# Reciprocal roots of two layer norms by Newton steps on VectorE in one run, the first norm's statistics early, the second layer's scale once at the end

### What is the reference?

```python
xn = _layernorm(x, axis=-1)               # (x - mean) / sqrt(var + 1e-5)
s = _L0_attn_ref(xn, wq, wk, wv, wo)      # causal linear attention, 16 heads, rope
g = _silu(_L0_ffn_ref(xn, Wg, W1, W2, W3))        # 8 experts, top 2
x = x + s * g
xn = _layernorm(x, axis=-1)
s = _L1_attn_ref(xn, ...)                 # begins with xn * rsqrt(mean(xn * xn) + eps) * g1
g = _silu(_L1_ffn_ref(xn, ...))           # 160 experts, top 8, and a shared one
x = x + s * g
```

### What does the change do?

Both norms' roots are worked out on VectorE by a first guess from the bits of the float and three Newton steps (`root`). The first norm's statistics (`norm0a`) move from slot 48 to slot 2 and get buffers of their own; from batch 1 on their root is taken together with that of the second norm in `res_add`, on 8 columns. The second attention's scale is kept as `mean + eps` for each batch in `r1all`, and GpSimd takes the power of all 32 columns once, after the last batch's second norm.

```diff
-STEPS = {0: ["res_comb", "scatter0"], 1: ["res_silu"], 2: ["res_gate"], 3: ["res_add", "shift_w"], 6: ["res_norm"],
-         9: ["res_r1"], 11: ["xn1_T", "xn1T_copy"], ...
+STEPS = {0: ["res_comb", "scatter0"], 1: ["res_silu"], 2: ["norm0a", "res_gate"], 3: ["res_add", "shift_w"], 6: ["res_norm"],
+         11: ["xn1_T", "xn1T_copy"], ...
-         43: ["rot"], 44: ["table"], 48: ["norm0a"], 51: ["norm0b"], ...
+         43: ["rot"], 44: ["table"], 51: ["norm0b"], ...
...
 GpSimd:
-            def s_norm0a(t):
-                rsqrt(rs[:])
-            def s_res_add(t):
-                rsqrt(rs[:])
             def s_res_norm(t):
-                rsqrt(r1[:])
+                if isinstance(here[0], int) and here[0] == NB:
+                    pool.wait_ge(once["r1_in"], 1)
+                    r1f = r1all[:].rearrange("p b t -> p (b t)")
+                    nc.gpsimd.tensor_tensor(r1f, r1f, neg_half[:], ALU.pow).then_inc(once["r1_ready"], 1)
...
 VectorE:
-            def norm_ask(src):
+            def stats(src, sums, mean, var):
                 for t in range(T):
-                    link(nc.vector.bn_stats(st[:, t, :], src[:, t, :]))
+                    link(nc.vector.bn_stats(sums[:, t, :], src[:, t, :]))
                 join_alone()
                 for t in range(T):
-                    link(nc.vector.bn_aggr(mv[:, t, :], st[:, t, :]))
+                    link(nc.vector.bn_aggr(mean[:, t, :], sums[:, t, :]))
                 join()
-                ask(nc.vector.tensor_scalar(rs[:], mv[:, :, 1], LN_EPS, None, ALU.add))
+                link(nc.vector.tensor_scalar(var, mean[:, :, 1], LN_EPS, None, ALU.add))
+            def root(first, end):
+                v, h, y, z = (x[:, first:end] for x in (rs, rs_half, rs_y, rs_z))
+                join()
+                link(nc.vector.tensor_scalar(rs_bits[:, first:end], v.bitcast(I32), 1, None, ALU.arith_shift_right))
+                link(nc.vector.tensor_scalar(h, v, -0.5, None, ALU.mult))
+                join()
+                link(nc.vector.tensor_scalar(y.bitcast(I32), rs_bits[:, first:end], -1.0, 1597463007.0, ALU.mult, ALU.add))
+                for i in range(3):
+                    join()
+                    link(nc.vector.tensor_tensor(z, y, y, ALU.mult))
+                    join()
+                    link(nc.vector.tensor_tensor(z, z, h, ALU.mult))
+                    join()
+                    link(nc.vector.scalar_tensor_tensor(v if i == 2 else y, z, 1.5, y, ALU.add, ALU.mult))
-            def norm_take(src, dst, name):
-                take()
+            def norm_take(src, dst, mean, scale, name):
+                join()
...
             def s_norm0a(t):
                 dve.wait_ge(*seen.next("x_loaded", 16))
-                norm_ask(xs)
+                stats(xs, st0, mv0, rs[:, T:2 * T])
+                if isinstance(here[0], int) and here[0] < 1:
+                    root(T, 2 * T)
...
             def s_res_add(t):
...
-                norm_ask(x1n)
+                stats(x1n, st, mv, rs[:, 0:T])
+                root(0, 2 * T)
...
             def s_res_norm(t):
...
-                ask(nc.vector.tensor_scalar(r1[:], ms1[:], RMS_EPS, None, ALU.add))
-            def s_res_r1(t):
-                take()
-                link(nc.vector.tensor_copy(r1all[:, batch[0], :], r1[:]))
+                last = nc.vector.tensor_scalar(r1all[:, batch[0], :], ms1[:], RMS_EPS, None, ALU.add)
+                if isinstance(here[0], int) and here[0] == NB:
+                    last.then_inc(once["r1_in"], 1)
+                else:
+                    link(last)
...
             link(nc.vector.tensor_copy(hji[:], ej[:]))
+            dve.wait_ge(once["r1_ready"], 1)
             link(nc.vector.tensor_scalar(nr1all[:], r1all[:], -1.0, None, ALU.mult))
```

More of the change, by code:

```diff
@@ L63 @@
     places_ready=1, idx_ready=1,
-    rsq_in=3, rsq_ready=3,
     x_loaded=16, xr_loaded=16, x1_stored=16, xn1T_stored=16, scattered=8 * T * TOPK1, scattered_b=8 * T * TOPK1,
@@ L70 @@
 )
-LINKS = dict(dve_link=155)
+LINKS = dict(dve_link=169)
 class Seen:
@@ L140 @@
         ATTENTION.setdefault(at, []).append((name, t))
-STEPS = {0: ["res_comb", "scatter0"], 1: ["res_silu"], 2: ["res_gate"], 3: ["res_add", "shift_w"], 6: ["res_norm"],
-         9: ["res_r1"], 11: ["xn1_T", "xn1T_copy"], 12: ["router1", "scatter_c"], 13: ["probs1"], 14: ["place0d"],
+STEPS = {0: ["res_comb", "scatter0"], 1: ["res_silu"], 2: ["norm0a", "res_gate"], 3: ["res_add", "shift_w"], 6: ["res_norm"],
+         11: ["xn1_T", "xn1T_copy"], 12: ["router1", "scatter_c"], 13: ["probs1"], 14: ["place0d"],
          15: ["topk1a"], 18: ["topk1b"], 20: ["topk1c"], 21: ["rank"],
          22: ["place_a"], 25: ["place_b"], 27: ["place_c"], 31: ["place_d"], 35: ["place_e"], 39: ["place_f", "xn1_copy"], 40: ["scatter"],
-         43: ["rot"], 44: ["table"], 48: ["norm0a"], 51: ["norm0b"], 56: ["xn0_T"], 57: ["xn0T_copy"], 64: ["gather0"], 65: ["scatter_b"],
+         43: ["rot"], 44: ["table"], 51: ["norm0b"], 56: ["xn0_T"], 57: ["xn0T_copy"], 64: ["gather0"], 65: ["scatter_b"],
          66: ["router0", "exp0"], 70: ["topk0a"], 77: ["topk0b"], 86: ["rank0", "shift0"], 87: ["place0a"], 88: ["place0b"], 89: ["place0c"]}
-LAST_STEPS = {0: ["res_comb"], 1: ["res_silu"], 2: ["res_gate"], 3: ["res_add", "shift_w"], 6: ["res_norm"], 9: ["res_r1"],
+LAST_STEPS = {0: ["res_comb"], 1: ["res_silu"], 2: ["res_gate"], 3: ["res_add", "shift_w"], 6: ["res_norm"],
               11: ["xn1_T", "xn1T_copy"], 12: ["router1", "scatter_c"], 13: ["probs1", "topk1a"], 14: ["topk1b"], 15: ["topk1c"], 16: ["rank"],
@@ L156 @@
         table.setdefault(at, [])[:0] = names
-RES = {"res_comb", "res_silu", "res_gate", "res_add", "res_norm", "res_r1", "xn1_T", "xn1T_copy", "router1", "probs1",
+RES = {"res_comb", "res_silu", "res_gate", "res_add", "res_norm", "xn1_T", "xn1T_copy", "router1", "probs1",
        "topk1a", "topk1b", "topk1c", "rank", "place_a", "place_b", "place_c", "place_d", "place_e", "place_f", "table", "weights_a", "weights_b",
@@ L334, in build @@
         silu_table = keep("silu_table", [1, 1], BF16)
-        neg_half, pause, ppause = keep("neg_half", [P, H]), keep("pause", [P, 1]), keep("ppause", [P, 1])
+        neg_half, pause, ppause = keep("neg_half", [P, NB * T]), keep("pause", [P, 1]), keep("ppause", [P, 1])
         r1all, nr1all = keep("r1all", [P, NB, T]), keep("nr1all", [P, NB, T])
@@ L368, in build @@
         jcol = sb("jcol", [P, JB])
-        st, mv, rs = sb("st", [P, T, 6]), sb("mv", [P, T, 2]), sb("rs", [P, T])
+        st, mv, rs = sb("st", [P, T, 6]), sb("mv", [P, T, 2]), sb("rs", [P, 2 * T])
+        st0, mv0, rs_bits = sb("st0", [P, T, 6]), sb("mv0", [P, T, 2]), sb("rs_bits", [P, 2 * T], I32)
+        rs_half, rs_y, rs_z = (sb(n, [P, 2 * T]) for n in ("rs_half", "rs_y", "rs_z"))
         mx0, l0, e0, sm0 = sb("mx0", [P, T]), sb("l0", [P, T, E0]), sb("e0", [P, T, E0]), sb("sm0", [P, T])
@@ L375, in build @@
         xr, x1n, xn1Tn = sb("xr", [P, T, D]), sb("x1n", [P, T, D]), sb("xn1Tn", [P, L])
-        ms1, r1, s8 = sb("ms1", [P, T]), sb("r1", [P, T]), sb("s8", [P, T])
+        ms1, s8 = sb("ms1", [P, T]), sb("s8", [P, T])
         w8, terms = sb("w8", [P, T, TOPK1]), sb("terms", [P, TERMS, E1])
@@ L434, in build @@
         once = {n: ctx.enter_context(nc.semaphore(n)) for n in ("const_ready", "zero_ready", "coef_in", "coef_exp", "neg_ready",
-                                                                "tab_ready", "row_ps", "row_ready", "first_done")}
+                                                                "tab_ready", "row_ps", "row_ready", "first_done", "r1_in", "r1_ready")}
         r0 = {n: ctx.enter_context(nc.semaphore(n)) for n in STREAM0}
@@ L1330, in _ @@
             seen = Seen(sems)
-            def rsqrt(v, name="rsq"):
-                pool.wait_ge(*seen.next(name + "_in"))
-                nc.gpsimd.tensor_tensor(v, v, neg_half[:, 0:v.shape[1]], ALU.pow).then_inc(sem[name + "_ready"], 1)
             def waited(name):
@@ L1428, in _ @@
             pool.wait_ge(loaded["zeros7"], 32 * (NB - 2))
+            here[0] = NB
             others(SPAN0 * PAGES0, LAST_STEPS, {"res"})
@@ L1462, in join_alone @@
                 nc.vector.memset(pause[:], 0.0)
[L1464 to L1470, removed]
-            def norm_ask(src):
+            def stats(src, sums, mean, var):
                 for t in range(T):
-                    link(nc.vector.bn_stats(st[:, t, :], src[:, t, :]))
+                    link(nc.vector.bn_stats(sums[:, t, :], src[:, t, :]))
                 join_alone()
                 for t in range(T):
-                    link(nc.vector.bn_aggr(mv[:, t, :], st[:, t, :]))
+                    link(nc.vector.bn_aggr(mean[:, t, :], sums[:, t, :]))
                 join()
-                ask(nc.vector.tensor_scalar(rs[:], mv[:, :, 1], LN_EPS, None, ALU.add))
-            def norm_take(src, dst, name):
-                take()
```

(17 more changed lines are left out.)

### Where does the old version spend its time?

The page is one execution under the profiler, slowest core; times in us unless marked ns, Lnnn a source line. Parts: engine busy times, 40 slices in busy tenths (PEclk is TensorE's granted clock), DMA queues, the critical chain, the costliest instruction groups (busy, mean ns, idle before and its releaser), DMA issues.

```text
span 1679.8 us, 24772 instructions
## 1 busy us (share of the span) xinstructions
PE 1073.5 (64%) x7728; PEld 853.1 (51%) x7728; DVE 878.8 (52%) x2899; ACT 632.4 (38%) x1431; POOL 673.7 (40%) x750
## 2 busy tenths in 40 slices
PE   0877575565676566566575628379757777787741
PEld 0755445445555445445455416258636666666630
DVE  3344744645545645645645514406054964865784
ACT  0342232232232232232222206257456666566631
POOL 2122325325425335335324450610554545544535
PEclk9997977777777777777877857689878888898875
DMA  6974422532522532522522735466444554564532
GB/s 220 284 241 155 149 73 88 163 98 87 164 97 88 161 99 86 163 92 87 164 91 85 250 140 149 137 187 206 151 138 122 183 183 147 175 206 145 160 113 57
DMA packets 178784, 242.88 MB, mean 145 GB/s; under 512 B 20017, under 2 KB 110833, under 8 KB 178033
## 3 DMA queue, kind: packets, MB, share of 16 engines
q1 hardware_dynamic: 158192, 199.55, 37.0%
q0 software_dynamic: 20480, 41.98, 8.5%
HBM read 129.73 MB, written 111.74 MB: 144 GB/s over the span
## 4 chain that ended last, share of the span: by engine, by line
PE 27%; another core or an unknown queue 25%; DVE 19%; issue 13%; POOL 5%; ACT 5%; DMA 3%; SPq 0%; DVEq 0%; POOLq 0%; ACTq 0%
PE GY L903 3%; POOL rows L1392 3%; PE U L977 2%; DVE V L2038 2%; PE X L813 2%; PE V L823 2%; PE GY L1019 2%; PE X L793 2%; POOL y L1441 2%; PE B L1000 1%; PE B L998 1%; DVE prod L1952 1%; DVE prod L1967 1%; DVE kv L1956 1%
## 5 line engine op out<-in xcount | busy, mean ns | idle before, releaser
L1441 POOL DMA_INDIRECT y<-y_rows,idxy x256 | 254.5, 994 | 319.4 <-DMA y_rows<-ys 165.1
L1361 POOL DMA_INDIRECT rows<-xs,idx x256 | 251.2, 981 | 71.0 <-issue 69.1
L1341 POOL TENSOR_TENSOR ppause<-neg_half 128x1 f32<-128x1 f32 x80 | 16.4, 205 | 473.3 <-DVE idx L1817 168.8
L2038 DVE SCALAR_TENSOR_TENSOR V<-y,w8all,V 128x128 f32<-128x128 f32 x232 | 82.5, 356 | 169.5 <-remote 86.4
L1657 DVE TENSOR_TENSOR att<-X,causal 128x512 f32<-128x512 f32 x128 | 83.1, 686 | 131.6 <-PE X L793 68.8
L977 PE MATMUL U<-ident,xg 128*128 128x128 f32 x576 | 100.7, 302 | 51.9 <-ACT xT L1240 29.1
L977 PEld LDWEIGHTS U<-ident,xg 128*128 128x128 f32 x576 | 70.8, 153 | 79.7 <-issue 68.4
L1204 ACT ACTIVATE wd<-GY 128x384 f32<-128x384 f32 x120 | 58.8, 490 | 123.1 <-PE GY L903 88.1
L1240 ACT ACTIVATE xT<-U 128x512 f32<-128x512 f32 x144 | 86.2, 599 | 36.0 <-remote 25.2
L1000 PE MATMUL B<-wff,xT 128*128 x512 | 81.3, 309 | 27.5 <-issue 16.7
L1249 ACT ACTIVATE h<-B 128x256 f32<-128x256 f32 (+1 forms) x144 | 69.6, 483 | 76.0 <-remote 58.0
(11 more groups left out here) (325 smaller groups left out, 2626.0 us busy)
## 6 DMA issues: line engine op xcount, KB each, us to landing
xg<-rows SPq DMA_DIRECT2D x144, 256.0 KB
y_rows<-ys SPq DMA_DIRECT2D x144, 256.0 KB
wd<-in_w0e SPq DMA_DIRECT2D x56, 576.0 KB
rows<-zero SPq DMA_DIRECT2D x25, 1024.0 KB, 5.5
rows<-zero SPq DMA_DIRECT2D x4, 3072.0 KB
wd<-rows SPq DMA_DIRECT2D x8, 1024.0 KB, 7.0
y_rows<-wd SPq DMA_DIRECT2D x24, 256.0 KB
wd<-in_wd SPq DMA_DIRECT2D x1, 5120.0 KB
```

The source lines that it names most:

```text
L1361: pool.indirect_dma_start(rows, bass.IndirectOffsetOnAxis(ap=idx[:, t * 8 + k:t * 8 + k + 1], axis=0), xs1[:, t, :], None)\
L1441: pool.indirect_dma_start(y8[:, i % RG, k, :], None, y_d[0:groups * Q * P, :], bass.IndirectOffsetOnAxis(ap=idxy[:, b, t * 8 + k:t * 8 + k ...
L2038: ins = nc.vector.scalar_tensor_tensor(o, y[:, k, :], w, o, ALU.mult, ALU.add)
```

### How long did it take before?

| | |
|---|---|
| time, median of 3 runs | 1682.6 us (1669.88 to 1684.97) |
| the profiled execution | 1681.56 us, span 1679.8 us |
| PE busy | 1073.5 us (64%) |
| VectorE (DVE) busy | 878.8 us (52%), 2899 instructions |
| ScalarE (ACT) busy | 632.4 us (38%) |
| GpSimd (POOL) busy | 673.7 us (40%), 750 instructions |
| mean granted TensorE clock | 0.797 |

### What was expected?

It took the first layer's batches as bound by waits passing between engines, no engine full. Six batches at 4.9 us, less 4, gave 25 us; half counted made 1669 us, between 1650 and 1689.

### Did it help?

Run time went up by 1.9%.

The kernel became slower: 1714.71 us, median of 10 runs (1694.13 to 1728.26), against 1680.74 us, median of 10 runs (1669.88 to 1691.33) of the kernel before on the same chip. The ratio is 1.0186, with a 95% interval of 1.0142 to 1.0230. The ratios with an interval compare fast runs alone: a run over 1.5% above the fastest of its kernel counts as slow and is left out.

The account below looks back on a forecast made before the run.

Parts of the forecast that it names:

- its largest term: Middle of the batch, first norm: VectorE's wait of 3.84 us for GpSimd's root disappears.
- The second norm comes earlier by some 1.1 us in a batch: Head of a loop batch: 4.25 us to the normalisation, less 2.3 of steps and 0.8 of statistics, gives 1.1 us.
- The eleven steps: Dependent VectorE steps replacing GpSimd's roots, 0.20 us each, about 2.3 us for both norms together.
- The wait of 3.84 us in the middle of the batch disappears, and counts: At the first norm VectorE stands 3.84 us for GpSimd's late root; counted as gain in six batches.
- GpSimd begins its next scatters 3 to 4 us earlier: Without two pows in front of its next scatters, GpSimd begins them some 3 to 4 us earlier.
- The strongest way to the other side: Waits swallow the middle's gain, statistics and steps delay VectorE's page products: about 1692 us; slower by over 1% got 0.11.
- Half of the gain counted: Of 25 us only half expected, as much of a batch's middle stands on DMA waits of unknown release: 1669 us.
- 1.5 and 2.3 us: VectorE's added work per batch: 1.5 us of statistics ahead of the gate, 2.3 us of root steps.

Follow-up runs that it names:

- the run of the residual's half: Against the kernel after, the first norm's statistics return to slot 48 and its root to GpSimd, the residual's pows stay gone; median 1737.13 us, size not settled.

### Why was the prediction wrong?

The main cause: the two roots on GpSimd that the change removed from the head of each batch were a break between 8 and 16 indirect DMAs, and without the break 24 of them go out back to back. Signals of TensorE (the raising of a semaphore behind a matmul) that fall far into such a row reach the other engines late, mostly near its end. In the batch shown, the second layer's router was through TensorE by the records at 674.20 us, and VectorE had its products at 690.68, 1.66 us after the last of the 24 DMAs was issued (689.02). Before, it had them 0.03 us after the recorded end of the matmuls. Five batches waited 82.9 us in sum ahead of these products, where seven had waited 16.2 us; most of that is made up later in the batch, since another product had been held before. In the batch shown, counted from the residual's addition, the router's products came 15.4 us later (11.48 before, 26.83 after), the next product of TensorE that VectorE waits for only 7.0 us later (28.58 and 35.61), and the interval to the next batch's addition grew by 1.7 us; over all batches 25.1 us remain. With 4.22 us of idle work on GpSimd in the place of the pows the whole change took 0.9922 (0.9877 to 0.9967) of the time before, and with GpSimd waiting for the router before it scattered, 0.9904 (0.9864 to 0.9945), both on a second chip, against 1.0186 as it stood on the first.

That the change with a break comes out at the forecast's size (1669 of 1682.6 is 0.992) doesn't bear the forecast out: its largest term was worth nothing by itself, and where the gain of 0.8 to 1.0% comes from is not shown.

Point by point:

- *The second norm comes earlier by some 1.1 us in a batch.* Right on average, though unevenly. From the start of the mixing step at the head of the batch to the normalisation the kernel before took 9.22 us in the batch shown (643.94 to 653.16) and the kernel after 8.59 us (660.45 to 669.04), 0.63 us less. In the four batches of the loop the gain was 3.54, 0.67, 0.18 and 0.62 us, on average 1.25. The eleven steps took 2.26 us, against an estimate of 2.3.
- *The wait of 3.84 us in the middle of the batch disappears, and counts.* It disappeared and counted for nothing. This was the largest term of the sum, taken six times; in the kernel before only four batches had such a wait (3.10 to 3.84 us). With the first norm's statistics early and its root on VectorE, and the residual's pows kept, the ratio was 1.0000 (0.9959 to 1.0042). The traces show why. Here is the middle of the batch before, and then after: the last of 12 indirect DMAs, ScalarE's copy that TensorE's next page waits for, and after also the normalisation.

```profile
713.13 0.96 POOL L1361 DMA_INDIRECT rows<-xs,idx  x1 [0.30 <-issue]
...
715.71 0.60 ACT L1198 ACTIVATE wd<-ACC 128x512 f32<-128x512 f32 x1 [9.56 <-remote]
```

```profile
729.26 1.14 DVE L1489 TENSOR_SCALAR xn<-xs,mv,rs 128x128 f32<-128x128 f32 x4
...
732.64 0.96 POOL L1356 DMA_INDIRECT rows<-xs,idx  x1 [0.30 <-issue]
733.78 0.60 ACT L1199 ACTIVATE wd<-ACC 128x512 f32<-128x512 f32 x1 [8.12 <-remote]
```

  VectorE normalises earlier now, while the DMAs still run, but ScalarE's copy of TensorE's transposes (recorded at 707.24 to 707.84 before, 726.75 to 727.35 after) still waits until the row of 12 ends. The root on GpSimd and the hold of TensorE's signal ended at the same event; taking away one of them left the other.
- *GpSimd begins its next scatters 3 to 4 us earlier, which was counted on the side of the gain.* This is the step that failed and turned the sign. It did begin them earlier, 0.39 us after the previous eight (668.26 to 668.65) instead of 4.1 us, and that closed the break: 82.9 us of waits for the router's products stood where 16.2 had been. Behind the loop the same closing joins 12 and 16 DMAs into 28, since the first pow had made GpSimd wait 26.51 us for VectorE's residual there (until 890.12). In that interval, 136.9 us instead of 117.7, ScalarE waits 26.13 us and goes on 2.4 us after the last DMA (after, timeline):

```profile
901.88 0.96 POOL L1356 DMA_INDIRECT rows<-xs,idx  x1 [0.30 <-issue]
905.22 0.28 ACT L1214 ACTIVATE wd<-U 128x128 f32<-128x128 f32 x1 [26.13 <-remote]
```

- *The strongest way to the other side is VectorE's own longer order, about 1692 us.* Wrong cause. With the pause on GpSimd, and with its wait for the router, VectorE kept the whole longer order and the loss was gone (0.9922 and 0.9904); with the statistics moved and the pows kept it lost nothing (1.0000). With the statistics and the root of the first norm put back where they were, the waits ahead of the router were there all the same (74.4 us in five batches). The price doesn't follow from its terms either: 1.5 and 2.3 us in each of six batches make 23 us, so 1705 us and not 1692.
- *Half of the gain counted, since the middle stands on waits of unknown release.* The caution was sound (half of 25 us off 1682.6 gives 1670, not 1669), but the release could have been read: in the kernel before, two long waits without a known releaser, both for TensorE's semaphores and not for a DMA, ended near the ends of GpSimd's rows of DMAs (675.27 beside 676.50; 715.71 beside 714.09). An unknown releaser that ends with another engine's work is a lead to follow, not a reason for a discount.

What stays open: where within the chip TensorE's signals are held. The kept traces narrow it down, since they hold the times of many of the raises of semaphores. In the batch shown TensorE raised the router's semaphore at 690.66 us and the next three at 692.14, 692.22 and 692.29. The last two stand behind one group of six matmuls each, recorded with 0.83 us a group and ended by 676.20; two such groups don't run in 0.15 us, so at least most of these matmuls had run before, and their signals came late. For the router's own matmuls late execution isn't ruled out. Up to 1050 us the trace of the kernel after has 453 raises by TensorE outside GpSimd's rows of indirect DMAs, none of them more than 0.06 us after the recorded end of its matmul, and 210 from the start of a row to 4.4 us after its last DMA, of which 111 came over 1 us late, up to 23.73 us. ScalarE's 451 were at most 0.40 us late, and of VectorE's 1568 four were over 1 us late, by at most 2.61.

The Trainium skill (Perfetto Trace Analysis, § Tensor Engine Instruction) says that the end of a matmul in the profile is an estimate from its size. Outside the rows the trace bears the estimate out, since no signal came more than 0.06 us after it; within a row it tells nothing of when the waiting engine goes on (674.20 and 690.68 us). The Trainium skill's page SBUF — State Buffer (§ SBUF: two separate sides) says that among the engines only VectorE and GpSimd contend for a port and that TensorE never waits on anyone. That speaks of ports, and late signals of matmuls that had run don't contradict it; but the pause of 4.22 us shows that in this kernel TensorE's consumers do depend on GpSimd's row of DMAs, in whatever place.

### What carries over to other kernels?

Before you take an instruction off an engine that issues DMAs, look at what it stands between: an idle stretch or a small operation may be the break that lets another engine's signals through. Where waits have no named releaser, lay their ends beside the other engines' rows of work, DMA issues above all. And a wait that is removed is a gain only if nothing else ends at the same event.

### What did the runs show of the hardware?

- While GpSimd issues indirect DMAs without a break (in the row of 24 one every 1.3 us), signals of TensorE that fall into the row come late: waits of 18.77 and 26.13 us ended 1.7 and 2.4 us after the row's end, while one of 7.73 us ended in the middle of it (680.10). Short rows do it too: in the kernel before, a row of 8 (111.5 to 121.3 us) went with a signal 7.0 us behind the recorded end of its matmul (123.06). Beside the first two DMAs of a row the router's products came at once (658.17 before, 662.81 with the pause).
- The held signals come out in bursts: three, each behind six matmuls, at 692.14, 692.22 and 692.29 us.
- Ends are near the row's end, not exact, and the place in the row doesn't settle the delay: in the run of the residual's half one batch got the router's products at 682.79, 10.7 us after their recorded end and before the last DMA of its row (685.98). In the kernel after, the router's signal came 16.5 us late where its matmuls ended 16.0 us into a row of 24, and 2.1 us late where they ended 12.9 us into another.
- A pow on GpSimd took 1.05 us for 4 columns, 4.22 us for 24 and 5.48 us for 32; eleven dependent steps on VectorE for 8 columns took 2.26 us.
